# Value steps two by two with four exponential tiles, half-size weight staging, and the FFN of each chunk one group later, in a fused attention and mixture-of-experts kernel

## The edit

- The value products of two steps run one after the other in slot 2 of every second step (`AV_AT`), so there are 6 places per group instead of 12; `pt` has four tiles instead of two, and the exponentials wait for the value product of four steps before.
- To make room, expert weights are staged in halves (1,024 columns instead of 2,048), and `att` and `attc` keep one buffer.
- The FFN of chunk u runs in group u+1. Group 0 has the transpose T alone; the last group has the FFN of chunk 30 and the H parts of chunk 31. The tail after it has the projection parts W0 and W1, then S0 and S1 of chunk 31, then W2 and W3; before, it had the four W parts.
- `plan` spreads the FFN and projection matmuls over the slots anew with the doubled value slot.

```diff
-        wstage = sb("wstage", [P, 2048])
+        wstage = sb("wstage", [P, 1024])
...
-        pt = [sb(f"pt{i}", [P, HG, 512], F32, p2) for i in range(2)]
+        pt = [sb(f"pt{i}", [P, HG, 512], F32, p2) for i in range(4)]
...
-        att = [sb(f"att{i}", [P, 512], F32, p2) for i in range(2)]
-        attc = sb("attc", [P, KC, T], F32, p2)
+        att = sb("att", [P, 512], F32, p2)
+        attc = sb("attc", [P, T], F32, p2)
...
-            b, g = u // NG, u % NG
-            first = ["P"] if u == 0 else []
-            wo = WO_AT[g] if b else []
-            nxt = ["T"] if u + 1 < U else []
-            return first + ["H0", "H1", "H2", "H3"] + wo + ["S0"] + nxt + ["S1"]
-
-        USES = [(u, k) for u in range(U) for k in parts_of(u)] + [(U, f"W{r}") for r in range(4)]
+            if u == 0:
+                return [(0, "T")]
+            wo = [(u, k) for k in WO_AT[u % NG]] if u // NG else []
+            f = u - 1
+            mine = [(f, f"H{r}") for r in range(4)] + wo + [(f, "S0"), (u, "T"), (f, "S1")]
+            return mine + ([(u, f"H{r}") for r in range(4)] if u == U - 1 else [])
+
+        LAST = [(U, "W0"), (U, "W1"), (U - 1, "S0"), (U - 1, "S1"), (U, "W2"), (U, "W3")]
+        USES = [key for u in range(U) for key in parts_of(u)] + LAST
...
-            return n2[s], 512 if kc < qt // 4 else P * (qt % 4 + 1), n2[s - 1] if s and j == HG - 1 else 0
-
-        ATT0, ATT1 = 20, 4
+            return n2[s], 512 if kc < qt // 4 else P * (qt % 4 + 1), n2[s - 2] + n2[s - 1] if slot % 8 == AV_AT else 0
+
+        ATT0, ATT1 = 20, 5
 
         M_AT = {"M1": 1, "M0": 25}
 
-        FFN0 = 35
+        CHUNK0 = 42
...
-                    dve.wait_ge(att_moved[c], 64 + 64 * u)
-                    nc.vector.transpose(att[c][:, :], den[:, :]).then_inc(att_done, 1)
+                    dve.wait_ge(att_moved[1 - c], 64 + 64 * (u + c))
+                    nc.vector.transpose(att[:, :], den[:, :]).then_inc(att_done, 1)
...
-                if j == 0:
-                    act.wait_ge(av_done, NS * u + s + 1)
+                if j == 0 and NS * u + s >= 4:
+                    act.wait_ge(av_done, NS * u + s - 1)
                 act.wait_ge(s2_ready, 48 * u + 4 * s + j + 1)
-                nc.scalar.activation(pt[s % 2][:, j, 0:nq], bS2[j % 2][:, 0:nq], ACT.Exp, scale=RS
+                nc.scalar.activation(pt[s % 4][:, j, 0:nq], bS2[j % 2][:, 0:nq], ACT.Exp, scale=RS
...
-                    if j == 3 and s > 0:
-                        av_step(u, s - 1, g)
-                    if slot == 1 and u:
-                        av_step(u - 1, NS - 1, (u - 1) % NG)
-                    for k, lo, hi in slices(u, slot):
-                        part(u, k, lo, hi)
-            av_step(U - 1, NS - 1, NG - 1)
-            for r in range(4):
-                part(U, f"W{r}", 0, WORK["W"])
+                    if slot % 8 == AV_AT:
+                        for t in (s - 2, s - 1):
+                            if t >= 0:
+                                av_step(u, t, g)
+                            elif u:
+                                av_step(u - 1, NS + t, (u - 1) % NG)
+                    for key, lo, hi in slices(u, slot):
+                        part(*key, lo, hi)
+            for t in (NS - 2, NS - 1):
+                av_step(U - 1, t, NG - 1)
+            for n, k in LAST:
+                part(n, k, 0, WORK[k[0]])
...
+            part(U, "W0")
+            part(U, "W1")
+            low_att(B - 1, 1, 1)
+            part(U - 1, "S0")
+            part(U - 1, "S1")
+            part(U, "W2")
+            part(U, "W3")
...
+            def load_w1(e, half):
+                sp.dma_start(wstage[:, :], ew1.rearrange("e (k p) n -> e p k n", p=P)[e, :, half, :]).then_inc(w1_ld, 16)
+
+            def load_w2(e, half):
+                sp.dma_start(wstage[:, :].rearrange("p (m n) -> p m n", m=MH // 2),
+                             ew2.rearrange("e (a m p) n -> e a p m n", a=2, p=P)[e, half, :, :, :]).then_inc(w2_ld, 16)
```

More of the change, by code:

```diff
@@ L296, in chunk_use @@
         def chunk_use(u):
-            return USE[(u - 1, "T")] if u else USE[(0, "P")]
+            return USE[(u, "T")]
         ringF = banks[6:8]
@@ L322, in layer_kernel @@
         APART = 1000
-        WORK = {"P": 4, "T": 4, "M": 1, "H": 12, "S": 24, "W": 12}
+        WORK = {"T": 4, "M": 1, "H": 12, "S": 24, "W": 12}
+        AV_AT = 2
         def widths(slot):
@@ L344, in plan @@
             parts = parts_of(u)
-            total = sum(WORK[k[0]] for k in parts)
+            total = sum(WORK[k[0]] for _, k in parts)
+            if u == 0:
+                return parts, [WORK["T"] if slot == CHUNK0 else 0 for slot in range(NS * HG)]
             own, others = [], []
@@ L353, in plan @@
                 others.append(max(vec, 0.8 + 2.2 * n2 / 256))
-            first = FFN0 if u == 0 else 0
-            if u == 0:
-                total -= WORK["P"]
             level = 0.0
             while True:
-                fill = [max(0, round(max(o, level) - w)) if slot >= first else 0
-                        for slot, (o, w) in enumerate(zip(others, own))]
+                fill = [max(0, round(max(o, level) - w)) for o, w in zip(others, own)]
                 if sum(fill) >= total:
@@ L368, in plan @@
                 extra -= cut
-            if u == 0:
-                fill[FFN0 - 2] += WORK["P"]
             return parts, fill
@@ L375, in schedule @@
             parts, fill = plan(u)
-            m_at = {k: a for k, a in M_AT.items() if k == "M1" or u + 1 < U}
+            m_at = {(u, k): a for k, a in M_AT.items() if k == "M1" or u + 1 < U}
             slots, ends, k, done = [], dict(m_at), 0, 0
@@ L380, in schedule @@
                 while room and k < len(parts):
-                    n = min(room, WORK[parts[k][0]] - done)
+                    n = min(room, WORK[parts[k][1][0]] - done)
                     got.append((parts[k], done, done + n))
@@ L384, in schedule @@
                     room -= n
-                    if done == WORK[parts[k][0]]:
+                    if done == WORK[parts[k][1][0]]:
                         ends[parts[k]] = slot
@@ L397, in after @@
         def after(u, slot, kinds, lag):
-            return [k for k, z in SCHEDULE[u][1].items() if k[0] in kinds and slot == z + lag]
+            return [key for key, z in SCHEDULE[u][1].items() if key[1][0] in kinds and slot == z + lag]
         def unended(u, kinds, lag):
-            return [k for k, z in SCHEDULE[u][1].items() if k[0] in kinds and NS * HG <= z + lag]
+            return [key for key, z in SCHEDULE[u][1].items() if key[1][0] in kinds and NS * HG <= z + lag]
         def att_value(b, gg, c):
@@ L418, in layer_kernel, with w2_slots, w1_slots @@
         LAST_ROWS = (3, 7, 11, 15)
-        W1_HIGH = (12, 13, 14, 16)
-        W1_LOW = (18, 20, 22, 24)
+        W1_HIGH = (12, 13, 27, 28)
+        W1_LOW = (18, 20, 29, 31)
+        def w2_slots(u):
+            if u == 0:
+                return (41, 42), (43, 44)
+            if u == 1:
+                return (None, None, 6, 7), (None, None, 8, 10)
+            return ((4, 5, 17, 18), (5, 7, 18, 20)) if u % NG == 1 else ((), ())
+        def w1_slots(u):
+            z = SCHEDULE[u][1][(u - 1, "H3")]
+            return (z + 3, z + 4, z + 20, z + 21), (z + 4, z + 6, z + 21, z + 23)
         def early_chunks(n, pair):
@@ L532, in _ @@
                     sp.wait_ge(rw1_lo, 1)
-                    load_w1(0)
+                    load_w1(0, 0)
                     load_v(0, 0, 0)
@@ L547, in pack @@
                 sp.wait_ge(att_done, 2 + 2 * u + c + 1)
-                if b:
+                if b or g // 2:
                     sp.sem_inc(sp_passed, 1)
-                    sp.wait_ge(att_split, att_value(b - 1, g // 2, c))
+                    sp.wait_ge(att_split, att_value(b, 0, c) if g // 2 else att_value(b - 1, 1, c))
                 for j in range(HG):
                     row = DH * (HG * (g % 2) + j)
-                    sp.dma_start(attc[row:row + DH, g // 2, 512 * c:512 * (c + 1)], att[c][32 * j:32 * j + DH, :]
+                    sp.dma_start(attc[row:row + DH, 512 * c:512 * (c + 1)], att[32 * j:32 * j + DH, :]
                                  ).then_inc(att_moved[c], 16)
@@ L572, in _ @@
                 if 0 < u < U - 1:
-                    s, v = f_end(chunk_use(u))
+                    s, v = f_end(chunk_use(u - 1))
                     sp.wait_ge(s, v)
@@ L576, in _ @@
                     load_disp(u + 1, (u + 1) % 2)
-                if g == 0:
-                    if u:
-                        s, v = f_end(USE[(u - 1, "S1")])
+                if g == 1:
+                    if b:
+                        s, v = f_end(USE[(u - 2, "S1")])
                         sp.wait_ge(s, v)
@@ L582, in _ @@
                                  ).then_inc(eb2_ld, 16)
[L583 to L586, removed]
+                    if b:
+                        sp.wait_ge(w2_split, 4 * b + 2)
+                        load_w2(b, 1)
```

(111 more changed lines are left out.)

## What the kernel has to compute

```python
def reference(x, w_qkv, w_o, rw1, rb1, rw2, rb2, ew1, eb1, ew2, eb2):   # x is (8, 1024, 256) f32
    xn = layernorm(x)
    # attention: 16 heads of 16, 1024 positions, causal
    q, k, v = split(per_head(xn @ w_qkv), 3)
    scores = where(tri, einsum('...hqd,...hkd->...hqk', q, k) / sqrt(256), -1e30)
    att = einsum('...hqk,...hkd->...qhd', softmax(scores), v) @ w_o
    # mixture of experts: top 2 of 8, capacity 1024, hidden 1024
    logits = relu(xn @ rw1 + rb1) @ rw2 + rb2
    vals, ids = top_k(logits, 2); probs = softmax(vals)
    disp = rows of xn at [expert, position], positions past 1024 dropped
    h = relu(einsum('enc,ech->enh', disp, ew1) + eb1)
    eo = einsum('enh,ehc->enc', h, ew2) + eb2
    y = sum over the 2 choices of eo[ids, pos] * probs * keep
    return x + att + y
```

## The kernel as it stood

| what | value |
|---|---|
| median of 3 runs | 1803.38 us (1802.1 to 1805.18) |
| profiled execution: own time, span | 1805.22 us, 1803.5 us |
| PE (TensorE) busy | 1720.1 us, 95% |
| DVE (VectorE) busy | 1383.7 us, 77% |
| ACT (ScalarE) busy | 1157.9 us, 64% |
| POOL (GpSimd) busy | 825.0 us, 46% |
| 0 to 400 us: PE busy, granted clock | 364.04 us, 0.97 |
| 400 to 450 us | 42.43 us, 0.90 |
| 450 to 900 us | 437.14 us, 0.99 |
| 1350 to 1740 us | 384.03 us, 1.00 |
| 1740 to 1780 us | 39.19 us, 1.00 |
| 1780 to 1803 us | 9.22 us, 0.73 |

### One profiled run, no edit

The page is one execution under the profiler, slowest core; times in us unless marked ns, Lnnn a source line. Parts: engine busy times, 40 slices in busy tenths (PEclk is TensorE's granted clock), DMA queues, the critical chain, the costliest instruction groups (busy, mean ns, idle before and its releaser), DMA issues.

```text
span 1803.5 us, 35679 instructions
## 1 busy us (share of the span) xinstructions
PE 1720.1 (95%) x12065; PEld 1100.4 (61%) x12065; DVE 1383.7 (77%) x4047; ACT 1157.9 (64%) x2425; POOL 825.0 (46%) x822
## 2 busy tenths in 40 slices
PE   6995999998899999999999999999999999999996
PEld 5874877774455566556555665665565556556654
DVE  6654788766588888888888888888888888888871
ACT  4542545455576777776777677776776677677764
POOL 5652555555433543443444434443533444344443
PEclk9997999998899999999999999999999999999998
DMA  9676555445144555455454545454555445444512
GB/s 323 220 170 200 174 177 167 151 140 142 46 104 68 105 80 103 79 96 95 77 92 75 101 75 101 78 106 77 98 95 96 86 69 101 75 89 78 89 28 36
DMA packets 158598, 196.76 MB, mean 109 GB/s; under 512 B 26619, under 2 KB 133507, under 8 KB 158288
## 3 DMA queue, kind: packets, MB, share of 16 engines
q1 hardware_dynamic: 134192, 172.63, 42.4%
q0 software_dynamic: 24224, 21.85, 8.1%
HBM read 112.80 MB, written 93.91 MB: 115 GB/s over the span
## 4 chain that ended last, share of the span: by engine, by line
PE 82%; DVE 5%; DMA 3%; ACT 3%; issue 3%; SPq 2%; POOL 1%; DVEq 0%; ACTq 0%; POOLq 0%
PE bank L1270 20%; PE bank L1402 15%; PE bank L1423 14%; PE bank L1304 13%; PE bank L1274 6%; PE bank L1275 5%; PE bank L1276 5%; DVE bank L1121 2%; DMA xd<-disp 2%; PE bank L1366 2%; SPq L470 2%; DMA xb<-in_L_attn_x_dram 1%; ACT pt L880 1%; ACT hf L899 1%; PE bank L1283 1%
## 5 line engine op out<-in xcount | busy, mean ns | idle before, releaser
L880 ACT ACTIVATE pt<-bank 128x512 f32<-128x512 f32 (+3 forms) x1536 | 746.0, 493 | 395.1 <-PE bank L1402 367.8
L1121 DVE CUSTOM_DVE_ANT_0 bank<-bank,causal 128x128 f32<-128x128 f32 (+3 forms) x1024 | 502.8, 498 | 180.1 <-PE bank L1304 166.1
L1402 PE MATMUL bank<-qs,ks 98*128 98x512 bf16 (+3 forms) x1536 | 519.3, 338 | 11.2 <-ACT pt L880 6.7
L1304 PE MATMUL bank<-ks,qs 96*128 96x512 bf16 (+3 forms) x1536 | 503.0, 330 | 15.3 <-DVE mxA L1121 6.6
L1124 DVE TENSOR_REDUCE mxB<-bank 128x1 f32<-128x512 f32 x512 | 348.6, 688 | 49.4 <-PE bank L1304 42.6
L1402 PEld LDWEIGHTS bank<-qs,ks 98*128 98x128 bf16 x1536 | 148.6, 97 | 305.8 <-ACT pt L880 217.3
L704 POOL TENSOR_SCALAR_AFFINE_SELECT pt<-pt 128x512 f32<-128x512 f32 x256 | 168.8, 660 | 353.0 <-ACT pt L880 352.7
L1423 PE MATMUL bank<-pt,vh 128*32 128x512 f32 (+3 forms) x3072 | 329.3, 501 | 0.6 <-POOL pt L704 0.6
L726 POOL TENSOR_TENSOR hl<-hf,hh 128x512 fp32r<-128x512 f32 x128 | 163.8, 1279 | 132.3 <-ACT hh L923 132.3
L1304 PEld LDWEIGHTS bank<-ks,qs 96*128 96x128 bf16 x1536 | 150.3, 99 | 50.4 <-DVE mxA L1121 16.9
L1270 PE MATMUL bank<-w2h,hl 128*128 128x256 f32 x512 | 178.4, 348 | 0.0
(11 more groups left out here) (156 smaller groups left out, 3107.5 us busy)
## 6 DMA issues: line engine op xcount, KB each, us to landing
qk_parts<-qst SPq DMA_DIRECT2D x64, 384.0 KB, 2.6
ks<-qk_parts SPq DMA_DIRECT2D x192, 128.0 KB, 4.4
qs<-qk_parts SPq DMA_DIRECT2D x192, 128.0 KB, 7.1
v_ones<-vst SPq DMA_DIRECT2D x64, 256.0 KB
wstage<-in_L_ffn_ew_dram SPq DMA_DIRECT2D x16, 1024.0 KB, 8.5
vh<-v_ones SPq DMA_DIRECT2D x32, 512.0 KB, 3.7
disp<-fill SPq DMA_DIRECT2D x8, 1088.0 KB, 11.9
xd<-disp SPq DMA_DIRECT2D x32, 272.0 KB, 8.6
```

The costliest lines, as they stand in the source:

```text
L880: nc.scalar.activation(pt[s % 2][:, j, 0:nq], bS2[j % 2][:, 0:nq], ACT.Exp, scale=RS).then_inc(exp_done, 1)
L1121: nc.vector.tensor_tensor_reduce(bank, bank, causal[:, 512 - nk:512], 1.0, LOWEST, ALU.add, ALU.max, accum_out=dst).then_inc(s1_max, 1)
L1304: o = mm(bank[:, 0:nk], qs[g][0:KR, qt // 4, j, P * (qt % 4):P * (qt % 4 + 1)], ks[g][0:KR, kc, j, 0:nk], start=True, stop=True)
L1402: o = mm(bank[:, 0:nq], ks[g][0:KR + MROWS, kt // 4, j, P * (kt % 4):P * (kt % 4 + 1)], qs[g][0:KR + MROWS, c, j, q0 - 512 * c:512], start ...
```

## A guess before measuring

The prediction took TensorE to set the pace in the 32 groups, with VectorE setting it between the pairs. From 1803 us it took 19 for the pairs and 3 for the later FFN: 1781 us, range 1762 to 1803.

## On the chip

Change in run time: +6.6%.

The changed kernel takes 1921.97 us (1920.75 to 1922.79) against 1802.74 us for the kernel before in the same measurement: 1.0659 times as long, 95% interval 1.0644 to 1.0673. The forecast was 1781 us, 1762 to 1803.

The account below looks back on a forecast made before the run.

Parts of the forecast that it names:

- staging in halves changes no arithmetic and should stay hidden: Expert-weight staging in half-size buffers: claimed to change no arithmetic and stay hidden, with no time put on it.
- give-back: Value-step pairs in the 32 groups: half of the saving of 38 us taken as lost, leaving -19 us.
- saved switches: Two value steps in one place save TensorE one change of about 0.2 us per 192 pairs, 38 us at most.
- VectorE's pace: Around the pairs: VectorE idles about 0.5 us in each, then sets the pace between pairs, where FFN matmuls are thinner.
- The other side as named: VectorE's 0.5 us per pair becomes TensorE waits, 96 us against 38; with half, about 1810 us; slower overall: 0.14.
- The FFN a group later: Empties group 0, adds 52 matmuls to the last group, puts 48 into the tail: -3 us for all this.
- The tail's wait of 7.12 us: TensorE's wait for the last projection's input, where 48 matmuls go; against that, final adds queue behind two more scattered ones.

## Review

### Why the prediction was wrong

**The main cause.** The kernel is 119 us slower, mainly because the second half of an expert's second weights arrives late. With the staging buffer halved, this half can be fetched only after the first has been split, within the group that needs it, and the change puts its load behind twelve key and query loads in SyncE's queue. ScalarE then stands 12 us at the conversion, its exponentials behind it, and TensorE behind those; afterwards TensorE runs 4 us at a clock of 0.50. Seven groups, the second ones of a batch row, took 58.3 instead of 42.2 us, 113 us in all. With that one load issued ahead of the others, and nothing else changed in the program, these groups took 44.1 us and the time fell from 1922.0 to 1825.6 us: this run shows 96 us of the 119.

**The step that failed: "staging in halves changes no arithmetic and should stay hidden".** The prediction asked what the halves compute, not when each half can be loaded. Full-size staging was filled in the group before its use. In the profile before, the second weights' one load was issued 20 us before ScalarE came to it, and landed at 606.98 us:

```profile
601.33 0.58 SPq L486 DMA_DIRECT2D wstage<-in_L_ffn_ew_dram  x1
...
621.03 0.64 ACT L809 ACTIVATE w2h<-wstage 128x512 fp32r<-128x512 f32 x1
```

A half-size buffer turns this one early load into a chain of load, convert, subtract, load, convert. The profile before had what was needed to ask: ScalarE converts between exponentials, in order, so any late operand there stops TensorE.

**The pairs: the saving was there, its give-back was read wrongly.** The forecast took 38 us of saved switches and half of it lost to VectorE's pace. TensorE's pairs do save: 1.64 and 0.79 us where single steps would take 1.78 and 0.91, 25 us over 192 pairs from this end alone. But the sign of the whole depends on the layout. With the half loaded ahead, pairs took 1825.6 us and single steps 1860.7; put alone into the kernel before, pairs took 1911.7 us, by the trace because FFN work moved ahead of the rows and weights it needs (42.8 us of waits for dispatched rows against 2.3); and with the half ahead, in the groups with neither weight work nor projection, 41.5 us with pairs stand against 41.1 with single steps. A saving on TensorE is no term to add up where each slot's filling decides which operand comes late.

**VectorE's pace on full score blocks was not the limit.** The forecast had it idle 0.5 us in a pair and set the pace between pairs. It was idle longer (1.40 us across one pair), but with the half ahead and the maximum of full blocks taken over half of their columns, 126 us less work for VectorE, the time fell by 7 to 10 us only; the maxima of the score blocks on the causal diagonal kept their length. With the half ahead alone, TensorE's waits between 450 and 1740 us were 54 us, against 22 in the kernel before: for the reading of an output bank (20.0), for the last maximum of a group (13.2), for those diagonal maxima (13.3), which come in the main just after a pair. These are delays of single results; that they alone take the pairs' saving is a reading of the trace, not tried by a run.

**The other side as named** (VectorE's idle time turned into waits, 1810 us) had the right sign and the wrong cause: with the half still late, single steps took 1950.9 us, more than pairs.

**The FFN a group later: -3 us forecast.** By the trace of the changed kernel with the half ahead, group 0 gained 16.7 us, group 1 lost 10.7 and the last group with the tail 9.8: about +4 us. Most of what group 1 lost is one more load behind the key and query loads: VectorE waited 4.94 us for the output bias, TensorE 5.50 us for VectorE, and TensorE's clock was 0.50 over the 5 us after that. With single steps, where TensorE waited 1.42 us there, group 1 took 43.1 instead of 51.2 us, and the three terms come to -3.5 us, near the forecast. The tail's wait of 7.12 us was filled, down to 1.46 as forecast, but the last projection's adds then waited for the scattered ones. What it gives beside that had been missed: the dispatched rows are loaded a whole group ahead. In the kernel before, where they are not, the pairs cost 108 us, 55 of them in the fourth groups of a batch row, where TensorE waits for these rows each time.

**What stays open.** With the half ahead the kernel is still 25 us over before. By the trace 13 us of it are the second groups, 44.1 against 42.2 us, some 4 us the first two groups and the last, and some 7 us the other groups, at 0.1 to 0.6 us each; which of their parts makes it was not tried.

### What to carry to other kernels

When a buffer is halved, write down for each half when its buffer comes free, what stands ahead of its load in the issuing queue, and at which instruction the engine that converts it will ask for it; bytes and arithmetic say nothing about that. A conversion placed between the instructions that feed the bottleneck should never be the first to wait for a load. After a change of schedule, read the waits by DMA first: seven waits of 12 us on ScalarE, an engine that is 60% busy, made most of the loss here.

### What the runs showed of the hardware

- A copy of two elements per partition on VectorE took 3.16 us beside two GpSimd subtractions in a row, and 0.16 us in the median where slots lay otherwise; it stayed blocked across both.
- A stall costs more than its length: after 12 us of standing TensorE ran at a clock of 0.50 over 4 us and at 0.75 over the next 4, and the group took 14.2 us longer than with that load issued ahead (58.3 against 44.1 us).
- Value steps on four column quarters save some 0.13 us at their end when a second step follows at once, whatever their widths (1.64 for 1.78 us, 0.79 for 0.91).
